# Graph attention and neighbour mean on one core: who copies the offset rows, in what pieces, and which engine takes the leaky parts

### Which function is being tuned?

```python
# layer 0
Wh, We = x @ W, ent @ W                                   # 8192 x 64 each
scores = (Wh @ a1)[:, None] + (We @ a2)[None, :]          # 8192 x 8192
e = where(scores > 0, scores, 0.2 * scores)               # leaky
e = where(adj > 0, e, -9e15)
x = layernorm(x + elu(softmax(e, axis=1) @ ent + x))
# layer 1
a = (adj == 1).astype(x.dtype)
x1 = a @ x / a.sum(axis=1, keepdims=True)
x = layernorm(x + concatenate([x1, x], axis=1) @ weight + bias)
```

### Which lines change?

The row copies go from GpSimd's program to SyncE's, each row by itself, in pieces of up to 16 tiles; TensorE waits for a piece before that piece's first tile. GpSimd no longer waits for the last rows before its repeated loads. VectorE takes four leaky parts a stretch instead of two. The load of the entities comes in two halves, each with its own pass on VectorE. In the last stretch two steps of the block before (`turn_x1`, `weigh_x1`) stand earlier in TensorE's order, and three steps stand later in VectorE's.

```diff
+R = P - J
+EH = JT // 2
-SPREAD = 9
+SPREAD = 16
-BY_VECTOR = (3, 26)
+BY_VECTOR = (3, 11, 19, 27)
...
-        def slot_runs(u):
-            q0, n = first_pair(u), pairs_of(u)
-            head = min(n, RING - q0 % RING)
-            runs = []
-            for q, m in ((q0, head), (q0 + head, n - head)):
-                for k in range(0, m, SPREAD):
-                    runs.append((slot(q + k), min(SPREAD, m - k) * PAIR))
-            return runs
-        def rows_due(u):
-            return 16 * sum(len(slot_runs(v)) for v in range(u + 1))
+        def row_pieces(u):
+            first, n = first_pair(u) * PAIR, pairs_of(u) * PAIR
+            pieces, t = [], 0
+            while t < n:
+                at = (first + t) % (RING * PAIR)
+                m = min(SPREAD, n - t, RING * PAIR - at)
+                pieces.append((t, at * IB, m))
+                t += m
+            return pieces
+        def rows_due(u, i):
+            return 16 * R * sum(len(row_pieces(v)) > i for v in range(u + 1))
...  SyncE
-            sp.dma_start(ent[:], ent_t.rearrange("p (t f) -> p t f", f=F)).then_inc(ld_ent, 16)
+            for k in range(2):
+                sp.dma_start(ent[:, k * EH:(k + 1) * EH, :], ent_t.rearrange("p (k n) -> k p n", k=2)[k]
+                             .rearrange("p (t f) -> p t f", f=F)).then_inc(ld_ent[k], 16)
+            def place_rows(u):
+                sp.wait_ge(rowst_in, u + 1)
+                for i, (_, at, n) in enumerate(row_pieces(u)):
+                    for k in range(R):
+                        sp.dma_start(off[J + k:J + k + 1, at:at + n * IB].rearrange("k (t i) -> k t i", i=IB),
+                                     rowst[k:k + 1, :].unsqueeze(1).to_broadcast([1, n, IB])).then_inc(rows_ld[i], 16)
...  SyncE, for each unit
                 if closes(u) and b >= 2:
                     store_x1(b - 2)
+                place_rows(u)
...  GpSimd
-            def place_rows(u):
-                pool.wait_ge(rowst_in, u + 1)
-                for at, n in slot_runs(u):
-                    pool.dma_start(off[J:P, at:at + n * IB].rearrange("k (t i) -> k t i", i=IB),
-                                   rowst[:, :].unsqueeze(1).to_broadcast([3, n, IB])).then_inc(rows_ld, 16)
...
-                for u in range(U - 1):
-                    if q == first_pair(u + 1) - (u == 0):
-                        place_rows(u)
-            place_rows(U - 1)
             for r in range(BP):
                 if r < ESLOTS:
                     pool.wait_ge(edge_st[r], stores_of(r))
...  VectorE
+            for k in range(2):
+                dve.wait_ge(ld_ent[k], 16)
+                part = slice(k * EH, (k + 1) * EH)
+                link(V.tensor_tensor(tmp[:, part], ent[0:J, part], wa[0:J, 1, :].unsqueeze(1)
+                                     .to_broadcast([J, EH, F]), ALU.mult), prep)
+                link(V.tensor_reduce(t_lo[0:J, part], tmp[:, part], AX.X, ALU.add), prep)
...  VectorE, among the flags made again for layer 1
-                if r == 14:
+                if r == 20:
                     evac(U - 2)
-                if r == 20:
+                if r == 25:
                     copy_x1T(last - 1)
-                if r == 25:
+                if r == 30:
                     split_yz(last - 1)
...  TensorE
             def add(g):
                 q = g // PAIR
+                u = [v for v in range(U) if first_pair(v) <= q][-1]
+                for i, (t, _, _) in enumerate(row_pieces(u)):
+                    if t == g - first_pair(u) * PAIR:
+                        pe.wait_ge(rows_ld[i], rows_due(u, i))
...
-                        if t == 24:
+                        if t == (24 if u + 1 < U else 10):
+                            pe.wait_ge(evac_step, 2 * u)
+                            turn_x1(UNITS[u][0] - 1)
+                        if t == (28 if u + 1 < U else 14):
                             if u + 1 < U:
                                 pe.wait_ge(rowst_in, u + 2)
-                            else:
-                                pe.wait_ge(evac_step, 2 * (U - 1))
-                            turn_x1(UNITS[u][0] - 1)
-                        if t == 28:
                             weigh_x1(UNITS[u][0] - 1)
-                    if t + 1 == n and u + 1 < U:
-                        pe.wait_ge(rows_ld, rows_due(u + 1))
```

More of the change, by code:

```diff
@@ L187, in gnn_program @@
         agg_ps = [ps[:, 3 * n:3 * n + 3, 0:3 * XU] for n in range(2)]
-        ld_ent = sem("ld_ent")
+        ld_ent = [sem(f"ld_ent{k}") for k in range(2)]
         xs_ld = [sem(f"xs_ld{k}") for k in range(2)]
@@ L221, in gnn_program @@
         rowst_in = sem("rowst_in")
-        rows_ld = sem("rows_ld")
+        rows_ld = [sem(f"rows_ld{i}") for i in range(4)]
         shift_in = sem("shift_in")
@@ L393, in power @@
                 pool.tensor_tensor(mom[:, 7, :], mom[:, 6, :], half[:, :], ALU.pow).then_inc(var_out, 1)
-            pool.wait_ge(ld_ent, 16)
+            pool.wait_ge(ld_ent[1], 16)
             load_adj(0)
@@ L490, in _ @@
             item_logits(0)
-            dve.wait_ge(ld_ent, 16)
-            link(V.tensor_tensor(tmp, ent[0:J], wa[0:J, 1, :].unsqueeze(1).to_broadcast([J, JT, F]), ALU.mult), prep)
-            link(V.tensor_reduce(t_lo[0:J], tmp, AX.X, ALU.add), prep)
+            for k in range(2):
[4 more added lines that the diff above has]
+                link(V.tensor_reduce(t_lo[0:J, part], tmp[:, part], AX.X, ALU.add), prep)
             V.tensor_reduce(small[0:J, 0:1], t_lo[0:J], AX.X, ALU.max).then_inc(range_in, 1)
@@ L718, in _, with flags_again @@
             last = BLOCKS - 1
-            for r in range(BP):
+            def flags_again(r):
                 v, k = divmod(r, GROUP)
@@ L724, in _ @@
                                 ALU.is_equal, saturate=False).then_inc(e2_made, 1)
+            for r in range(BP):
+                flags_again(r)
                 if r == 8:
@@ L816, in take_rows @@
                 if u:
-                    act.wait_ge(rows_ld, rows_due(u - 1))
+                    for i in range(len(row_pieces(u - 1))):
+                        act.wait_ge(rows_ld[i], rows_due(u - 1, i))
                 A.copy(rowst[:, :], turn_r).then_inc(rowst_in, 1)
@@ L907, in _ @@
             turn_items(0)
-            pe.wait_ge(ld_ent, 16)
+            for k in range(2):
+                pe.wait_ge(ld_ent[k], 16)
             EIGHT = HALF // F
@@ L997, in _ @@
             turn_parts(0)
-            pe.wait_ge(rows_ld, rows_due(0))
             add(0)
```

### What does the profiler show before the change?

How to read it: one execution, slowest core, us unless ns; L and a number is a source line. 1 busy time by engine, 2 the same in 40 slices (tenths; PEclk the granted TensorE clock), 3 DMA queues, 4 the chain that set the end, 5 groups by cost and what they waited for, 6 DMA issues and landing times.

```text
span 1546.5 us, 42204 instructions
## 1 busy us (share of the span) xinstructions
PE 1342.8 (87%) x18313; PEld 722.0 (47%) x18576; DVE 1025.1 (66%) x1662; ACT 1146.9 (74%) x1112; POOL 361.7 (23%) x593
## 2 busy tenths in 40 slices
PE   6589769888989898988989898998898979998996
PEld 3233323334333333433334333333433339998996
DVE  7856887866886788678777867787682653332222
ACT  0688879989999999999999999999999960000000
POOL 1211432232232224232323322232211210000000
PEclk9799999999999999999999999999999999999998
DMA  7968999999999999999999999999986999997970
GB/s 195 184 127 154 210 184 212 163 208 162 213 157 224 178 210 165 219 179 191 192 192 193 168 220 175 213 158 222 180 174 104 201 198 280 312 318 253 305 251 22
DMA packets 135331, 304.14 MB, mean 197 GB/s; under 512 B 31953, under 2 KB 32017, under 8 KB 135017
## 3 DMA queue, kind: packets, MB, share of 16 engines
q0 software_dynamic: 79824, 219.58, 76.8%
q1 hardware_dynamic: 53017, 77.62, 15.7%
q10 hardware_dynamic: 2304, 4.20, 0.7%
HBM read 386.88 MB, written 66.91 MB: 293 GB/s over the span
## 4 chain that ended last, share of the span: by engine, by line
issue 31%; ACT 28%; PE 27%; DVE 6%; DMA 5%; POOL 1%; SPq 0%; POOLq 0%; ACTq 0%; DVEq 0%
ACT prob L802 19%; PE ps L989 18%; ACT ps L793 7%; PE ps L977 6%; DMA off<-rowst 3%; DVE best L536 2%; PE ps L1043 2%; DMA adjb<-adj_t 1%; DVE off L521 1%; ACT rowst L818 1%; DMA edge<-adj_t 1%; PE ps L964 1%; DVE ps L543 1%; DMA ent<-ent_t 1%; DVE top L578 0%
## 5 line engine op out<-in xcount | busy, mean ns | idle before, releaser
L802 ACT ACTIVATE prob<-ps,t_lo 125x1024 f32<-125x1024 f32 x528 | 580.6, 1100 | 58.3 <-PE ps L977 57.8
L989 PE MATMUL ps<-prob,ent 125*32 125x256 f32 x8448 | 577.1, 391 | 15.4 <-ACT denT L811 15.4
L793 ACT ACTIVATE ps<-s_bc,t_hi 125x1024 f32<-125x1024 f32 x503 | 562.1, 1118 | 15.9
L989 PEld LDWEIGHTS ps<-prob,ent 125*32 125x32 f32 x8448 | 223.1, 110 | 341.6 <-issue 195.3
L977 PE MATMUL ps<-off,negrow 128*128 128x512 bf16 x793 | 265.4, 390 | 125.9 <-ACT ps L793 38.7
L521 DVE TENSOR_SCALAR off<-adjb,code 125x1024 bf16<-125x1024 bf16 x528 | 234.6, 486 | 172.1 <-DMA adjb<-adj_t 108.7
L989 PE MATMUL ps<-prob,ones 125*32 125x256 f32 x4224 | 330.6, 385 | 0.0
L536 DVE TENSOR_TENSOR best<-best,off 125x2048 bf16<-125x2048 bf16 x264 | 321.7, 1219 | 1.1
L418 POOL DMA_DIRECT2D edges<-edge x214 | 122.3, 571 | 600.6 <-DVE edge L531 600.4
L1043 PE MATMUL ps<-adjb,off 125*128 125x129 f16 x4224 | 246.9, 222 | 16.8 <-DVE ps L737 8.6
L1043 PEld LDWEIGHTS ps<-adjb,off 125*128 125x128 fp8e4 x4224 | 246.2, 99 | 17.4 <-DVE ps L737 8.8
(11 more groups left out here) (122 smaller groups left out, 471.6 us busy)
## 6 DMA issues: line engine op xcount, KB each, us to landing
adjb<-adj_t POOLq DMA_DIRECT2D x264, 512.0 KB, 16.0
edges<-edge POOLq DMA_DIRECT2D x231, 256.0 KB, 14.2
off<-edges SPq DMA_DIRECT2D x77, 768.0 KB, 5.2
edge<-adj_t POOLq DMA_DIRECT2D x33, 512.0 KB, 10.7
s_bc<-s_row SPq DMA_DIRECT2D x8, 512.0 KB, 8.0
ent<-ent_t SPq DMA_DIRECT2D x1, 2112.0 KB, 8.3
x_d<-x SPq DMA_DIRECT2D x8, 260.0 KB, 19.5
xs<-x_t SPq DMA_DIRECT2D x8, 256.0 KB, 12.2
```

The source lines that it names most:

```text
L793: A.activation(score[g % 2][0:J], s_bc[0:J, b % 2, :], ACT.Relu, bias=t_hi[0:J, jt:jt + 1]).then_inc(relu_in, 1)
L802: A.activation(prob[0:J, g % PROBS, :], score[g % 2][0:J], ACT.Exp, bias=t_lo[0:J, jt:jt + 1]).then_inc(prob_in, 1)
L989: ins = M(ps[r * COL:(r + 1) * COL, 4 + k // 2, k % 2 * QUART:(k % 2 + 1) * QUART], side, pr[:, r * QUART:(r + 1) * QUART], start=fresh an ...
```

### How long did it take before?

| | |
|---|---|
| three runs | 1540.26, 1547.48, 1547.72 us; median 1547.48 |
| the profiled execution | 1548.35 us, span 1546.5 us |
| mean granted TensorE clock | 0.963 of full speed |
| TensorE matmuls busy | 1342.8 us (87%) |
| ScalarE busy | 1146.9 us (74%) |
| VectorE busy | 1025.1 us (66%) |
| GpSimd busy | 361.7 us (23%) |
| GpSimd's DMA queue | 219.58 MB, 76.8% of the 16 engines' span |
| hardware queue of SyncE's transfers (q1) | 77.62 MB, 15.7% |

### What happened to the run time?

Change in run time: -0.64%.

The changed kernel took 1534.09 us (median of nine runs, 1529.13 to 1538.14), the kernel before 1544.38 us on the same chips (1539.02 to 1547.72). The ratio is 0.9936, with a 95% interval from 0.9921 to 0.9951: faster by about 10 us, a quarter of what was forecast. The profiled execution took 1536.38 us, its span is 1534.6 us, the mean granted clock 0.965 of full speed (0.963 before).

A forecast was written before the change was run, and what follows sets the result against it. ScalarE was taken to set the pace from the end of the startup to about 1,260 us. Gains of 13 + 17 + 8 + 3 = 41 us from 1547.5 gave 1506.5, predicted as 1507 us, range 1484 to 1533.

The forecast's parts named there:

- Row copies: Short early stretches: TensorE waited 34.0 us for row copies; issued from SyncE, 16 tiles awaited, half goes: 17 us.
- Leaky parts: ScalarE's pace: 26 leaky parts move to VectorE, 29 us at most, some back as waiting; 13 us counted.
- The rival by which late parts hold TensorE and make the kernel slower: VectorE's 26 more parts (33 us) arrive late behind adjacency loads, holding TensorE and ScalarE: 1560 us; slower, chance 0.05.
- The end: GpSimd's repeated loads, which waited up to 14.1 us for the last rows, start earlier: 8 us.
- Startup: Entity load of 8.35 us ahead of two VectorE passes; halves overlap: 3 us.

### Why the prediction failed: the largest term did not come, and the reordered last stretch had no term

The forecast was 1507 us, 41 us less than before, from four terms; the change brought 10 us.

**Main cause.** Two steps of the prediction failed, and together they are the 31 us that did not come. It counted 17 us for row copies issued by SyncE in pieces of 16 tiles, and TensorE's wait for them did not fall at all: 36.9 us, 34.0 before. And it listed no term for the reordered steps of the last stretch, though the diff shows them, which put them at nothing; they cost 13 to 15.5 us. The other misses and an unforeseen gain, below, about cancel.

**The last stretch, no term, 13 to 15.5 us lost.** TensorE transposes and weighs the block before's `x1` at tiles 10 and 14 instead of 24 and 28. But it needs VectorE's evacuation before the one and VectorE's copy before the other, and VectorE makes them behind flags 20 and 25, which come at the pace of the repeated loads. Its rows after the change:

```profile
1204.64 1.23 DVE L729 TENSOR_SCALAR off<-edge 125x2048 fp8e4<-125x2048 bf16 x1 [1.26 <-DMA edge<-adj_t]
1205.78 0.68 DVE L612 COPY acc<-ps 128x512 f32<-128x512 f32 x1
...
1217.12 1.23 DVE L729 TENSOR_SCALAR off<-edge 125x2048 fp8e4<-125x2048 bf16 x1 [1.21 <-DMA edge<-adj_t]
1218.27 0.68 DVE L676 COPY yb<-ps 128x512 f32<-128x512 f32 x1
```

TensorE runs in program order, so its scores stopped there, for 10.74 us at the first step and 1.76 us at the second, and ScalarE with them; the last stretch took 81.6 us instead of 68.2. With only these two steps at tiles 16 and 22 the kernel took 1518.57 us instead of 1534.09 (13.0 us less when each is set against the kernel before beside it), and the last stretch 67.9 us. With only the evacuation put earlier nothing was won (1536.98 us), for the wait moved from the first step to the second, 15.23 us. This loss and the 5.2 us lost at the very end used up what the rest of the change, the leaky parts apart, had won: the whole change with two leaky parts a stretch took 1544.71 us, 1.0014 of the kernel before. So the 10 us that came are those of the four leaky parts.

**Row copies, 17 us forecast, none seen.** The prediction expected half of TensorE's 34.0 us to go because the copies leave GpSimd's queue and only 16 tiles are awaited. The wait became 36.9 us, and 36.2 us with the copies moved alone. First, GpSimd's program was not what held them. At each of the five stretches that wait, the four of the first block and the one behind it, GpSimd's first issue or copy followed 0.28 us after ScalarE had written the rows; in the second stretch of the kernel before (start us, us, what):

```profile
70.79 0.28 issue
71.07 6.07 DMA off<-rowst
```

Counted from the rows' being written, the copies of the first stretch, 10 tiles in both kernels, had landed after 7.7 us from GpSimd and after 8.2 us from SyncE. The Trainium skill, "DMA: Bandwidth & Descriptors", section "Issuing engines are not separate DMA queues", says that transfers started by different engines run on the same 16 DMA engines and interleave. By that the move alone should not speed a copy, and here it didn't. Second, the limit of 16 took little from what is awaited first at these five: 10, 14, 16, 6 and 16 tiles, where the whole stretches have 10, 14, 18, 24 and 34 (the 6 is where the ring ends). Even the cuts from 24 to 6 and from 34 to 16 brought the landing only from 9.6 to 9.2 and from 12.3 to 11.2 us. Third, single rows mean three issues one behind the other. In the second stretch the kernel before had one copy, 6.07 us; after, the chain shows two issues of 0.75 us and then 7.26 us for the third copy, so that the same 14 tiles had landed 8.9 instead of 6.4 us after the rows were written. A first piece of 2 tiles did bring the wait to 27.1 us and the kernel to 1517.92 us, so the size of the awaited piece was a lever, only not at 16. This piece and the two steps at tiles 16 and 22 were not tried in one kernel.

**Leaky parts, 13 us forecast.** The mechanism was right, and in the whole change nearly the size. Alone the four parts took 5.9 us off (1538.23 us against 1544.09), less than half of the forecast; in the whole change they are worth 10.6 us (1534.09 us with four, 1544.71 us with two; 13.1 when each is set against the kernel before beside it). Of ScalarE's 29.0 us, some 20 come back as waiting, as the prediction had it in kind: in the stretches 4 to 16 of the whole change it waited 9.8 us for scores with two parts and 30.5 us with four. The 21.6 us by which its waits rose from the kernel before to the kernel after are no measure of this, since 13.6 us of the new waits lie in the last stretch and have the cause above. The rival by which late parts hold TensorE and make the kernel slower didn't come: in the whole change VectorE was early, and waited 93.2 us for ScalarE's exponentials before its own parts.

**The end, 8 us forecast, 10.2 seen behind the last stretch, by luck.** The stage from the last stretch to the last store fell by 10.2 us (277.8 to 267.6): the repeated loads start at 1143.8 us instead of 1174.4, and the flags are done at 1235.9 us instead of 1274.3, ahead of the last exponential. With the copies moved but the old order of the last stretch this part did not fall at all (278.7 us), because VectorE then waits 23.3 us at its copy for the late transposes. So starting the loads earlier, which was the prediction's reason, was not enough; the reordering that it did not count is needed too, only not to tiles 10 and 14.

**Startup, 3 us forecast, none seen.** The halves did finish VectorE's passes 2.3 us sooner, and VectorE then waited 2.3 us longer for GpSimd's reduction, which ended at the same time. VectorE's row behind it, before and after (start us, us, operation, idle before and what ended it):

```profile
22.71 0.16 DVE L499 TENSOR_TENSOR small<-small 128x1 f32<-128x1 f32 x1 [2.00 <-POOL small L399]
```

```profile
22.71 0.16 DVE L504 TENSOR_TENSOR small<-small 128x1 f32<-128x1 f32 x1 [4.28 <-POOL small L412]
```

GpSimd begins its part when the whole of the entities has landed, at 11.2 us in both kernels, and its reduction starts at 22.30 us in both, behind 9.74 and 9.81 us in which the profile shows it waiting for nothing. VectorE's values for it were there at 20.7 us before and at 18.4 us after, so they did not set that start; what did is not shown.

**What was not foreseen and helped.** In the kernel before GpSimd waited for the rows in its program order, and its next loads and stores waited behind it. Its timeline before shows a hold of 4.29 us and then four stores and four loads in one burst, of which the first half is shown:

```profile
1026.54 2.97 POOL L407 DMA_DIRECT2D off<-rowst  x3 [4.29 <-ACT rowst L818]
1029.50 0.59 POOL L418 DMA_DIRECT2D edges<-edge  x1
1030.09 0.59 POOL L389 DMA_DIRECT2D adjb<-adj_t  x1
1030.65 0.61 POOL L418 DMA_DIRECT2D edges<-edge  x1
1031.25 1.01 POOL L389 DMA_DIRECT2D adjb<-adj_t  x1
```

Without that, the median adjacency load landed in 10.7 us instead of 16.0, VectorE's wait for them between 240 and 1170 us fell from 86.6 to 0.9 us, and the middle stretches were about 11 us shorter in the traces, with two leaky parts (961.2 to 949.7 us with the copies moved alone, 948.3 in the whole change with two parts) as with four (951.1 to 939.7). That the loads came sooner because the hold and the burst are gone, and not for another effect of moving the copies, is argued and not shown. By the medians the gain may be less, since moving the copies alone made the kernel 0.3% slower; how much less isn't settled.

**What was not foreseen and cost.** From the issue of the last store to the end of the span it is 8.7 to 8.8 us in all six kernels whose row copies are SyncE's, and 3.4 or 3.5 us in the two where they are GpSimd's: 5.2 us, with no busy instruction in it. In the trace's records a drain of GpSimd ends there, 10.77 us long after and 5.55 us before. Why it grew was not tried.

In sum by the traces: +1.2 us early, -21.5 in the middle (half leaky parts, half GpSimd's queue), +13.4 in the last stretch, -10.2 behind it, +5.2 at the end, together -11.9.

### What carries over to other kernels?

Price every line that a diff moves in an in-order engine's program, not only the lines that its title names: a step placed earlier is a stall as long as whatever feeds it is timed by something slower, and mending the first wait of an exchange only uncovers the next. When a wait is for a copy, ask how large the first awaited piece is against what was awaited before, and how many issues stand ahead of it; here another issuing engine and a limit that the shortest stretches never reach changed nothing. An engine that issues everyone's loads should not wait for a late result in its program order.

### What did the runs show of the hardware that was not expected?

A copy of 4 KB between partitions, the last of three issued in a row, took 5.0 us beside the adjacency traffic, and one of 28 KB 7.3 us: a seventh of the bytes saved less than a third of the time. The span behind the last store, with nothing computing, was 3.5 or 8.7 us according to which engine had issued the row copies, the last of them more than 370 us before.
